# Mask products of the next head between the transposes, and a new table of slots

**Profiler page.** How to read it: one execution, slowest core, us unless ns; L and a number is a source line. 1 busy time by engine, 2 the same in 40 slices (tenths; PEclk the granted TensorE clock), 3 DMA queues, 4 the chain that set the end, 5 groups by cost and what they waited for, 6 DMA issues and landing times. The chain is left out here.

```text
span 1562.2 us, 41353 instructions
## 1 busy us (share of the span) xinstructions
PE 1382.0 (88%) x11952; PEld 1200.1 (77%) x11952; DVE 1149.4 (74%) x3853; ACT 1078.1 (69%) x3236; POOL 882.6 (56%) x1002
## 2 busy tenths in 40 slices
PE   3799999999999999999999999999999999999973
PEld 3577788878778887877888787878878787878763
DVE  5767777778777777877777777877777777777742
ACT  1676777776777777677777767777777777777631
POOL 2016556565655656565565656566565656566555
PEclk8889999999999999999999999999999999999986
DMA  8445555454545544454454544545445454444400
GB/s 241 131 121 141 136 157 142 131 142 124 148 135 147 149 125 143 131 150 136 138 154 125 137 137 144 145 137 151 129 127 145 136 156 137 148 131 123 137 8 13
DMA packets 231015, 210.46 MB, mean 135 GB/s; under 512 B 29536, under 2 KB 230400, under 8 KB 230912
## 3 DMA queue, kind: packets, MB, share of 16 engines
q1 hardware_dynamic: 230912, 209.47, 48.2%
HBM read 150.68 MB, written 8.39 MB: 102 GB/s over the span
## 5 line engine op out<-in xcount | busy, mean ns | idle before, releaser
L748 ACT ACTIVATE Pb<-bias,nmax 128x256 f32<-128x256 f32 x1024 | 510.1, 501 | 220.1 <-DVE nmax L969 197.4
L969 DVE CUSTOM_DVE_ANT_0 bias<-pS,bias 128x256 f32<-128x256 f32 x1024 | 388.5, 419 | 54.9 <-PE pS L511 50.3
L510 PE MATMUL pS<-Ks,Qs 128*128 128x256 f32 x1024 | 305.6, 358 | 48.7 <-DVE nmax L969 38.9
L521 PE MATMUL pT<-ident,Pb 128*128 128x128 f32 x2048 | 312.0, 275 | 5.1 <-DVE PT L849 3.2
L510 PEld LDWEIGHTS pS<-Ks,Qs 128*128 128x128 f32 x1024 | 201.4, 197 | 110.6 <-DVE nmax L969 70.9
L511 PE MATMUL pS<-mneg,ident_b 128*128 128x256 bf16 x1024 | 273.8, 285 | 0.0
L521 PEld LDWEIGHTS pT<-ident,Pb 128*128 128x128 f32 x2048 | 237.6, 141 | 11.9 <-ACT PT L723 5.2
L430 POOL TENSOR_TENSOR g_hl<-th,g_hl 128x512 fp32r<-128x512 f32 x128 | 164.6, 1287 | 136.4 <-ACT g_hl L791 136.4
L478 PE MATMUL M<-hT,w_hl 128*128 128x256 f32 x1536 | 214.8, 289 | 3.0 <-DVE hT L1032 2.0
L478 PE MATMUL M<-w_hl,g_hl 128*128 128x256 f32 x1536 | 206.9, 287 | 6.5 <-POOL g_hl L430 6.5
L723 ACT ACTIVATE PT<-pT 128x512 f32<-128x512 f32 x352 | 204.4, 581 | 0.0
(11 more groups left out here) (141 smaller groups left out, 2449.7 us busy)
## 6 DMA issues: line engine op xcount, KB each, us to landing
bias<-fside SPq DMA_DIRECT2D x256, 512.0 KB, 4.8
Qs<-qk SPq DMA_DIRECT2D x384, 64.0 KB, 2.8
Ks<-qk SPq DMA_DIRECT2D x384, 64.0 KB, 2.6
src<-x SPq DMA_DIRECT2D x32, 256.0 KB, 4.9
out<-u SPq DMA_DIRECT2D x32, 256.0 KB, 5.0
mask_w<-mask SPq DMA_DIRECT2D x32, 64.0 KB, 4.5
PT<-W SPq DMA_DIRECT2D x1, 1024.0 KB, 9.3
grids<-B_grid SPq DMA_DIRECT2D x3, 256.0 KB, 6.0
```

The source lines that it names most:

```text
L510: mm(pS[n % 2][:, t, :], Qs[:, hd // 2, t * P:(t + 1) * P], Ks[:, hd, :], start=True, stop=False)
L521: last = nc.tensor.transpose(pT[n % 2][:, k, t * P:(t + 1) * P], Pb[:, n % P_RING, t, k * P:(k + 1) * P], ident[:])
L748: act.activation(Pb[:, n % P_RING, t], bias[:, n // GROUP % 2, n % GROUP, t], ACT.Exp, scale=-1.0, bias=nmax[:, n, t:t + 1], accum_out=sum ...
L969: dve.tensor_tensor_reduce(out=bias[:, n // GROUP % 2, n % GROUP, t], in0=pS[n % 2][:, t], in1=bias[:, n // GROUP % 2, n % GROUP, t], scal ...
```

**Old kernel.**

| | value |
|---|---|
| time, median of 3 | 1563.31 us |
| the profiled execution | 1564.03 us, span 1562.2 us |
| mean granted TensorE clock | 0.977 |
| TensorE products (PE) | 1382.0 us busy, 88%, 11952 instructions |
| TensorE weight loads (PEld) | 1200.1 us, 77% |
| VectorE (DVE) | 1149.4 us, 74% |
| ScalarE (ACT) | 1078.1 us, 69% |
| GpSimd (POOL) | 882.6 us, 56% |

**Task.**

```python
B, S, D = src.shape                                   # 32, 256, 256
x = _ln(src) * (1.0 + scale) + shift
q = (x @ Wq + bq).reshape(B, S, N_HEAD, HEAD_DIM).transpose(0, 2, 1, 3)   # k, v alike
scores = jnp.einsum('bhqd,bhkd->bhqk', q / math.sqrt(HEAD_DIM), k)
scores = scores + attention_bias
scores = jnp.where(src_mask, -jnp.inf, scores.astype(jnp.float32))
probs = jax.nn.softmax(scores, axis=-1).astype(v.dtype)
ctx = jnp.einsum('bhqk,bhkd->bhqd', probs, v)
x = x + (ctx.transpose(0, 2, 1, 3).reshape(B, S, D) @ Wo + bo)
h = _ln(x) * g2 + beta2
return x + _gelu2(h @ W1 + b1) @ W2 + b2
```

**Patch.** The two mask products of head n+1 leave its even slot and stand one slot earlier, behind the first and the second transpose of head n-2; the first of them opens the bank, with the waits for the mask and for VectorE's maxima of head n-1. The scores of a head are then two products on end, the last of which closes the bank. The mask products of head 0 stand in the last slot of the sequence before, or in the prologue. Several slots of all engines are drawn up anew.

```diff
--- before.py
+++ after.py
@@ -40,16 +40,16 @@
 
 
 
-AT_SP = {"src": 16, "mask": 7, "scatter": [7, 30], "bias": [7, 21, 2, 3], "store": 11}
-AT_POOL = {"power1": 0, "mask": 25, "power2": 16, "x2b": 30, "one_plus_tanh": [20, 20, 26, 28],
+AT_SP = {"src": 15, "mask": 7, "scatter": [7, 31], "bias": [7, 21, 2, 3], "store": 13}
+AT_POOL = {"power1": 0, "mask": 25, "power2": 15, "x2b": 29, "one_plus_tanh": [20, 20, 28, 29],
            "g low": [23, 25, 31, 31], "u low": 12, "products": 4, "u1": 11, "u2": 0, "sides": 17, "side_sum": 19,
            "centre_sum": 19}
-AT_PE = {"x.T": 8, "qk": [17, 28], "v": 7, "rec.T": 3, "rec spread": 4, "wo": 10, "h.T": 16,
-         "ffn1": [18, 19, 23, 26], "ffn2": [28, 32, 33, 33], "stencil": 14}
-AT_ACT = {"x.T": 11, "qk": [16, 29], "rec.T": 0, "rec spread": 1, "h.T": 14, "x": 3, "h": 13,
-          "tanh": [16, 19, 22, 25], "gelu high": [21, 23, 27, 28], "relu": 25}
-AT_DVE = {"norm1": 0, "x split": 15, "qk split": [19, 29], "v": 6, "rec": 1, "context": 5, "x2": 13, "h split": 16,
-          "gelu": [21, 22, 25, 27], "u high": 9, "edges": 4, "edge sums": 6, "z": 23, "x3": 33}
+AT_PE = {"x.T": 12, "qk": [17, 29], "v": 7, "rec.T": 2, "rec spread": 3, "wo": 10, "h.T": 16,
+         "ffn1": [18, 19, 23, 26], "ffn2": [28, 31, 33, 33], "stencil": 14}
+AT_ACT = {"x.T": 11, "qk": [16, 29], "rec.T": 0, "rec spread": 1, "h.T": 13, "x": 3, "h": 13,
+          "tanh": [16, 19, 22, 25], "gelu high": [21, 23, 27, 28], "relu": 24}
+AT_DVE = {"norm1": 0, "x split": 15, "qk split": [19, 31], "v": 6, "rec": 1, "context": 5, "x2": 13, "h split": 16,
+          "gelu": [21, 22, 25, 27], "u high": 9, "edges": 3, "edge sums": 6, "z": 23, "x3": 34}
 PT_ON_ACT = [0, 1, 2, 4, 5, 8, 9, 10, 11, 13, 14]
 
 
@@ -501,17 +501,22 @@
 
                 if n % 8 == 0:
                     pe.wait_ge(scat[n // 8], (i + 1) * (16 * 4 * PARTS))
-                if n == 0:
-                    pe.wait_ge(s_mneg, i + 1)
-                if n >= 2 or not (isinstance(i, int) and i == 0):
-                    pe.wait_ge(s_ttr, i * 32 + 2 * n - 2)
                 hd = head_of(n)
                 for t in range(NT):
-                    mm(pS[n % 2][:, t, :], Qs[:, hd // 2, t * P:(t + 1) * P], Ks[:, hd, :], start=True, stop=False)
-                    last = mm(pS[n % 2][:, t, :], ident_b[:], mneg[:, par, t, :], start=False, stop=True)
+                    last = mm(pS[n % 2][:, t, :], Qs[:, hd // 2, t * P:(t + 1) * P], Ks[:, hd, :], start=False,
+                              stop=(t == NT - 1))
                 last.then_inc(s_S, 1)
 
-            def transposed_probs(i, n):
+            def mask_product(i, par, n, t):
+
+                if t == 0:
+                    if n == 0:
+                        pe.wait_ge(s_mneg, i + 1)
+                    if n >= 2 or not (isinstance(i, int) and i == 0):
+                        pe.wait_ge(s_ttr, i * 32 + 2 * n - 2)
+                mm(pS[n % 2][:, t, :], ident_b[:], mneg[:, par, t, :], start=(t == 0), stop=False)
+
+            def transposed_probs(i, n, masked):
 
                 pe.wait_ge(s_exp, i * 32 + 2 * n + 2)
                 if n >= 2 or not (isinstance(i, int) and i == 0):
@@ -520,6 +525,8 @@
                     for t in range(NT):
                         last = nc.tensor.transpose(pT[n % 2][:, k, t * P:(t + 1) * P],
                                                    Pb[:, n % P_RING, t, k * P:(k + 1) * P], ident[:])
+                        if masked and k == 0:
+                            mask_product(*masked, t)
                 last.then_inc(s_T, 1)
 
             def context(i, par, gr):
@@ -560,6 +567,8 @@
                 pe.wait_ge(s_xhl, 1)
                 qk_product(0, 0, 0, M1)
                 qk_product(0, 0, 1, M0)
+                for t in range(NT):
+                    mask_product(0, 0, 0, t)
                 pe.wait_ge(ld_w[4], 16)
                 pe.wait_ge(ld_c, 16 * 11)
                 w1_raw = PT[:].rearrange("p a t s -> p (a t s)")[:, 2048:4096].rearrange("p (k n) -> p k n", k=NC)
@@ -579,10 +588,18 @@
                     if h % 2 == 0 and att:
                         scores(i, par, n)
                     if h % 2 == 1:
+                        masked = None
+                        if att and n + 1 < H:
+                            masked = (i, par, n + 1)
+                        elif nxt:
+                            masked = (i + 1, 1 - par, 0)
                         if n >= 2 and att:
-                            transposed_probs(i, n - 2)
-                        if n < 2 and post:
-                            transposed_probs(b, n - 2 + H)
+                            transposed_probs(i, n - 2, masked)
+                        elif n < 2 and post:
+                            transposed_probs(b, n - 2 + H, masked)
+                        elif masked:
+                            for t in range(NT):
+                                mask_product(*masked, t)
                         gr = n // GROUP - 1
                         if n % GROUP == 2 and gr >= 0 and att:
                             context(i, par, gr)
```

**Estimate beforehand.** It took TensorE to bound the attention loop: 55 us saved on weight loads, of which the earlier wait and other waits leave a little over half, 30 us, giving 1533 us, range 1506 to 1567.

**After the run.** Slower: a run takes 3.0% more time than it did.

The changed kernel took 1609.08 us, the median of four runs (1598.34 to 1619.05), against 1562.45 us before: a ratio of 1.0297, 95% interval 1.0226 to 1.0368. It is slower. The profiled execution took 1605.17 us, with a span of 1603.4 us. The four executions lie 21 us apart, and the longer ones had the lower mean granted clock of TensorE: 1598.34, 1605.17, 1612.99 and 1619.05 us at 0.976, 0.970, 0.963 and 0.960.

A forecast was written before the change was run, and what follows sets the result against it.

The forecast's parts named there:

- a block which TensorE gets through sooner shortens the pass: Attention loop: TensorE, busy 88% of the span with short waits and no gaps between blocks, sets the time of a sequence.
- a mask product behind a transpose lets it off half of its weight load: First two transposes of each head: only the short identity load is left to cover, saving 0.11 us a head, 55 us.
- the earlier wait would cost some of it: Mask products' wait for VectorE's maxima, one slot earlier: about 38 us over the span before, it should grow.
- The strongest way to the other side: Transposes bound by f32 columns, nothing saved, earlier wait doubles: adds 20 to 38 us, near 1585 us; slower given 0.21.

**Why the prediction was wrong.**

The prediction was 1533 us, faster, by way of TensorE; the kernel took 1609.08 us, against 1562.45 before. The main cause of the loss is the new table of slots and not the new order: the new order with the old slots took 1572.72 us (ratio 1.0056), the old order with the new slots 1645.22 us (ratio 1.0516). The steps of the prediction in turn:

**That a block which TensorE gets through sooner shortens the pass: only in part.** It held as far as TensorE was not waiting. But in the first slots of a sequence (a sequence is 32 slots, two for each head) it waits for VectorE's maxima, before as after, and what is saved ahead of such a wait only makes the wait longer. The kernel before with only this wait brought forward took 1560.64 us (ratio 0.9989), though the wait grew from 38.9 to 50.9 us: the same idle time stood elsewhere.

**That a mask product behind a transpose lets it off half of its weight load, 0.11 us a head and 55 us in all: wrong.** This is the first step that failed. The prediction took the durations of the loads (97 and 197 ns) for their price. The starts of the blocks say otherwise (timeline after, TensorE):

```profile
809.47 0.27 PE L526 MATMUL pT<-ident,Pb 128*128 128x128 f32 x1
809.58 0.27 PE L517 MATMUL pS<-mneg,ident_b 128*128 128x256 bf16 x1
809.68 0.27 PE L526 MATMUL pT<-ident,Pb 128*128 128x128 f32 x1
809.79 0.27 PE L517 MATMUL pS<-mneg,ident_b 128*128 128x256 bf16 x1
809.90 0.38 PE L526 MATMUL pT<-ident,Pb 128*128 128x128 f32 x2
810.04 0.94 PE L478 MATMUL M<-xT,wq_hl 128*128 128x256 f32 x6
...
811.50 0.40 PE L506 MATMUL pS<-Ks,Qs 128*128 128x256 f32 x2
811.74 1.57 PE L478 MATMUL M<-hT,w_hl 128*128 128x256 f32 x12
```

A transpose still takes 0.10 to 0.11 us with the short load behind it. The six products take 0.57 us and the two scores 0.24, 0.81 us together. Before, the four products of scores and masks took 0.49 us, and four transposes with an f32r product behind them 0.35 us (811.85 to 812.20 us in the trace), 0.84 us together. The saving is 0.03 us a head here. Where an f32r product stands behind the scores, the same change loses:

```profile
819.89 0.28 PE L526 MATMUL pT<-ident,Pb 128*128 128x128 f32 x1
...
820.47 0.48 PE L506 MATMUL pS<-Ks,Qs 128*128 128x256 f32 x2
820.79 1.57 PE L478 MATMUL M<-hT,w_hl 128*128 128x256 f32 x12
```

That is 0.90 us for transposes, masks and scores, against 0.85 us before (809.48 to 810.33 us in the trace). About 5 of the 16 heads are of this kind, so the change is worth 0.1 to 0.2 us a sequence, 3 to 6 us in all, an estimate from these steps, in place of 55. The 0.43 us that the prediction used was for the transposes of x, with other transposes behind them.

**That the earlier wait would cost some of it: wrong as a cause.** Alone it cost nothing (1560.64 us, above). The new order with the old slots took 1572.72 us, 0.56% slower. There TensorE waits 54.3 us for the maxima (38.9 before), and longer in three other places for ScalarE's and VectorE's results, such as 47.2 us for `th` (40.6 before) and 41.3 us for `xn` (33.8 before); that this follows from the transposes ending later is likely, and not shown.

**The strongest way to the other side** (transposes bound by their columns, and an earlier wait that doubles, near 1585 us) had the sign and one part of the outcome: next to nothing was saved. That the transposes are bound by their columns is not shown. It put the rest on the earlier wait, and the loss does not come from there. The range that it names, 20 to 38 us, added to 1563 gives 1583 to 1601 us, so 1585 was its low end.

**What was left out: the slots.** The prediction gave the new table no term at all, and it holds the main cause. Most of the loss goes with one number in it: VectorE's four edge products of the stencil (128x8 each) moved from slot 4 to slot 3, ahead of the maxima of head 2. With that number alone put back, the changed kernel took 1568.31 us instead of 1609.08.

The number does not act by itself, though. With the edge products and also `x3`, another VectorE instruction, back in their old slots, the changed kernel took 1603.37 us. There VectorE's instructions of this stretch take as long as before the change (4.50 against 4.56 us), but TensorE's longest distance between two starts in the first slots is 2.4 to 2.7 us, where it was 1.6 to 2.0 with the new order and all the old slots, and there are 23 half-clock pieces of about 1.5 us where that kernel had none. So other new slots cost as well. One that the rows show is TensorE's four transposes of x, 0.43 us, which stood ahead of this wait in slot 8 and moved to slot 12; no run put them back alone.

The trace says how one slot is worth that much. In the changed kernel the edge products start 0.36 us after a GpSimd product of 1.27 us has started, and the first of them ends with it. The third starts with the next GpSimd product (1.29 us), and ends with that. Of the edge products, each takes 0.15 us where nothing holds it and up to 1.25 us where it is held. The cast of the context starts with a GpSimd product too (1.09 us) and takes 1.33 us instead of 0.81; in both kernels it ends 0.3 us behind the end of the GpSimd product beside which it began (842.88 and 842.59 us, 639.56 and 639.28). With the edge products in slot 4, these two groups and the subtraction behind the cast overlap less with GpSimd's products, 1.38 us less in sum (5.24 to 3.86 us, and 4.56 in the kernel before); of TensorE's two waits of 1.18 and 1.84 us one was left, of 1.81 us, and the period at full clock fell by 1.35 us, from 46.74 to 45.39. The Trainium skill, SBUF — State Buffer, "Who interferes with whom", says that a VectorE instruction with two SBUF inputs contends with a GpSimd instruction that reads SBUF, that casts can contend as well, and that the later one is blocked until the earlier has ended; the trace agrees (0.15 against 1.25 us, and 0.81 against 1.33 us), and the custom instructions that read PSUM stay at 0.41 us beside the same GpSimd products. No run took GpSimd's products away, so that part rests on the traces.

The rest of the loss is the clock. TensorE's long wait in this stretch is followed by 3.4 us at half clock, in 8 sequences of the profiled execution of the changed kernel, at 1.5 us each, about 12 us. A rereading of the table of slots for each engine, beside the waits of the stretch where it acts, would have shown that the edge products go in front of the very maxima that TensorE waits for, and that the transposes of x leave the place ahead of it.

**What to carry to other kernels.**

When a change comes with a new table of slots or a new order on several engines, price the table first and by itself: find the producer that the bounding engine waits for, and look at what the table puts in front of it. The price of a TensorE product is the distance between starts in the same surroundings, with the same kind of product behind it; the duration of a weight load that overlaps is not a price. Small VectorE instructions beside GpSimd's long ones cost up to eight times their own length here (1.25 against 0.15 us), so read from the trace where they start. And a slot that is put back alone need not bring the old time: with one number back the kernel took 1568.31 us, with two 1603.37.

**What the runs showed of the hardware.**

- Edge products of VectorE, 128x8 f32 with both inputs in SBUF, took 0.15 us or up to 1.25 us, close to the 1.27 to 1.29 us of the GpSimd product beside them; the sum of four was 1.59, 2.09 and 2.27 us in three kernels that differ in slots alone.
- TensorE's granted clock fell to 1.2 GHz for 3.4 us in the first slots of a sequence, from 0.4 us before the end of TensorE's gap to 1.7 us behind it (for 6.8 us in 6 of 29 pieces with the old order and the new slots). The longest distance between two starts in that stretch, and the half-clock pieces from 200 to 1480 us:

| kernel | longest distance, us | half-clock pieces, of sequences |
|---|---|---|
| before | 1.14 to 1.57 | 0 of 28 |
| before, wait brought forward | 1.45 to 1.95 | 0 of 28 |
| new order, old slots | 1.57 to 2.00 | 0 of 28 |
| changed, edge products put back | 2.00 to 2.12 | 9 of 28 |
| changed | 2.11 to 2.15 | 8 of 27 |
| changed, edge products and x3 put back | 2.36 to 2.73 | 22 of 27 |
| changed, masks in the even slot | 1.52 to 2.62 | 25 of 26 |
| old order, new slots | 2.61 to 2.62 | 26 of 26 |

  The distance alone does not decide it: with the masks in the even slot, two sequences with 1.52 us had a half-clock piece and one with 2.62 us had none.

- So a long wait of TensorE can cost more than its length: in the kernel with the old order and the new slots, a period of 48.35 us is the 45.70 us of before plus about 1.5 us of half clock and about 1.1 us of the rest, an estimate that takes the 1.5 us from the changed kernel.
- The order of products inside a bank, masks first or last, and a bf16 product between two f32 transposes, changed the steps by 0.03 us a head one way and 0.05 the other.
